# W and its mask queued six pieces ahead, sparse mask in pairs, sums of x before sums of squares

**Profiler page.** The page is one execution under the profiler, slowest core; times in us unless marked ns, Lnnn a source line. Parts: engine busy times, 40 slices in busy tenths (PEclk is TensorE's granted clock), DMA queues, the critical chain, the costliest instruction groups (busy, mean ns, idle before and its releaser), DMA issues.

```text
span 1162.1 us, 14431 instructions; the slowest of 8 cores (1158.0 to 1162.1 us)
## 1 busy us (share of the span) xinstructions
PE 1123.1 (97%) x5172; PEld 566.6 (49%) x5172; DVE 761.1 (65%) x540; ACT 444.5 (38%) x378; POOL 366.7 (32%) x388
## 2 busy tenths in 40 slices
PE   4779999999989999999999999999999999999998
PEld 1234444445545555555555555555555555555554
DVE  0003111118997999999998787877878787887811
ACT  0000000004435755746546362635364545445230
POOL 3101111111686823515324141414151423223131
PEclk9979999999999999999999999999999999999999
DMA  8999999999989859476485646555555647372100
GB/s 135 186 179 193 200 183 190 183 179 174 206 196 170 159 142 172 106 158 120 103 158 116 132 100 135 107 120 100 119 113 105 128 91 146 72 161 66 37 19 28
DMA packets 45574, 156.47 MB, mean 135 GB/s; under 512 B 5312, under 2 KB 5312, under 8 KB 37440
## 3 DMA queue, kind: packets, MB, share of 16 engines
q0 software_dynamic: 22176, 113.29, 56.9%
q1 hardware_dynamic: 23328, 42.26, 11.7%
HBM read 245.74 MB, written 16.78 MB: 226 GB/s over the span
## 4 chain that ended last, share of the span: by engine, by line
PE 77%; DMA 12%; POOL 4%; issue 3%; DVE 2%; ACT 1%; POOLq 0%; DVEq 0%; ACTq 0%
PE ps L252 30%; PE ps L248 30%; PE ps L308 13%; DMA w1r<-w_in 8%; DMA WmT<-W_in 4%; POOL WmT L722 2%; PE ps L236 1%; DVE S L368 1%; PE ps L331 1%; ACT w1r L540 1%; PE ps L229 1%; PE ps L293 0%; POOL yb L731 0%; POOL yb L728 0%; POOL aux L739 0%
## 5 line engine op out<-in xcount | busy, mean ns | idle before, releaser
L368 DVE TENSOR_REDUCE S<-w1r 128x128 f32<-128x4096 f32 x80 | 352.6, 4412 | 16.0 <-ACT w1r L540 15.8
L248 PE MATMUL ps<-Ab,w2T 128*128 128x512 bf16 x864 | 327.5, 379 | 0.0
L252 PE MATMUL ps<-WmT,w2T 128*128 128x512 bf16 x864 | 327.5, 379 | 0.0
L308 PE MATMUL ps<-w2T,w1r 128*128 128x512 bf16 x832 | 182.8, 382 | 5.1 <-DMA w1r<-w_in 5.0
L540 ACT ACTIVATE w1r<-xi 128x4096 f32<-128x4096 bf16 x16 | 58.0, 3622 | 309.7 <-DMA xi<-x_in 260.4
L354 DVE TENSOR_TENSOR Ab<-ps,aux 128x512 bf16<-128x512 f32 x32 | 20.1, 684 | 222.4 <-PE ps L308 217.5
L540 ACT ACTIVATE w1r<-w2T 128x4096 f32<-128x4096 bf16 x32 | 115.9, 3623 | 90.7 <-DVE S L368 90.7
L248 PE MATMUL ps<-Ab,xi 128*128 128x512 bf16 x384 | 145.5, 379 | 0.0
L252 PE MATMUL ps<-WmT,xi 128*128 128x512 bf16 x384 | 145.5, 379 | 0.0
L248 PE MATMUL ps<-Ab,w1r 128*128 128x512 bf16 x384 | 145.5, 379 | 0.0
L252 PE MATMUL ps<-WmT,w1r 128*128 128x512 bf16 x384 | 145.5, 379 | 0.0
(11 more groups left out here) (80 smaller groups left out, 1062.8 us busy)
## 6 DMA issues: line engine op xcount, KB each, us to landing
w1r<-w_in POOLq DMA_DIRECT2D x64, 512.0 KB, 22.6
w2T<-x_in POOLq DMA_DIRECT2D x32, 1024.0 KB, 10.6
w1r<-x_in POOLq DMA_DIRECT2D x16, 1024.0 KB, 10.3
aux<-xres_in SPq DMA_DIRECT2D x64, 256.0 KB, 3.8
out_t<-aux SPq DMA_DIRECT2D x64, 256.0 KB, 5.7
xi<-x_in POOLq DMA_DIRECT2D x15, 1024.0 KB, 10.5
aux<-sm_in SPq DMA_DIRECT2D x32, 256.0 KB, 15.7
w2T<-w_in POOLq DMA_DIRECT2D x8, 512.0 KB, 32.6
```

What stands on the lines that cost most here:

```text
L248: m = t.matmul(unit_bank(y_unit(i))[:, :], xc(i, c), Ab32[:, c, :], start=(c == 0), stop=(c == SC - 1))
L252: m = t.matmul(unit_bank(f_unit(i))[:, :], xc(i, c), WmT32[:, c, :], start=(c == 0), stop=(c == SC - 1))
L308: i = t.matmul(ps[(b % 2) * 4 + j][:, :], w1s[:, n % 8, dd, j * 128:(j + 1) * 128], w2T32[:, d, :], start=(d == 0), stop=(d == SC - 1))
L368: v.tensor_reduce(dst, src.rearrange("p (h k l) -> p k h l", h=8, l=4), AX.XY, ALU.add).then_inc(read, 1)
```

**Old kernel.**

| what | before |
|---|---|
| median of 3 runs | 1166.39 us (1164.87, 1166.39, 1187.29) |
| the profiled execution, its span | 1163.61 us, 1162.1 us |
| spans of the 8 cores | 1158.0 to 1162.1 us |
| granted TensorE clock, by core | 0.991 to 0.995 |
| TensorE busy (PE) | 1123.1 us (97%) |
| VectorE busy (DVE) | 761.1 us (65%) |
| ScalarE busy (ACT) | 444.5 us (38%) |
| GpSimd busy (POOL) | 366.7 us (32%) |
| moved by DMA | 156.47 MB, mean 135 GB/s |

**Task.**

```python
xn = _layernorm(x, axis=-1)                       # x: 2 x 4096 x 4096 f32, 8192 rows
attn = jnp.einsum('ds,td->st', w1, w2) * sparse_mask
y = jnp.einsum('bds,st->bdt', xn, attn) + b2
ffn = jnp.einsum('bsh,oh->bso', xn, W * mask.astype(W.dtype))
out = x + jax.nn.gelu(y, approximate=False) + ffn
```

**Change tried.** The loads of the sparse mask go in pairs of chunks (16 of 512 KB in place of 32 of 256 KB). Six slots hold pieces of the mask of W, three of them in `ta`, `tb` and `tv` (buffers of terms that ScalarE writes later, and now only after the masks there are used). Six pieces of W are issued ahead of the first mask product, with x tile 6 in the middle; pieces 6 and 7 and x tile 7 follow after the first two. The residual tiles 4 and 5 are loaded first, after 12 masked chunks instead of 24. The sum of x of tiles 1 to 7 is taken ahead of the sum of its squares.

```diff
-        fms = aux.ap().bitcast(BF16)
+        fms = [aux.ap().bitcast(BF16)[:, 0:2048], aux.ap().bitcast(BF16)[:, 2048:4096],
+               aux.ap().bitcast(BF16)[:, 4096:6144], ta.ap().bitcast(BF16),
+               tb.ap().bitcast(BF16), tv.ap().bitcast(BF16)]
...
-            x_sums(0)
-            squares_sum(0)
-            for j in range(1, 4):
-                statistics(j)
+            for j in range(4):
+                x_sums(j)
+                squares_sum(j)
             group_first(0)
-            statistics(4)
-            statistics(5)
+            for j in (4, 5):
+                x_sums(j)
+                squares_sum(j)
             group_moments(0)
             group_scales(0)
-            statistics(6)
-            statistics(7)
+            for j in (6, 7):
+                x_sums(j)
+                squares_sum(j)
...
+                if i == 0:
+
+                    s.wait_ge(w_mask, 20)
...
                     s.wait_ge(small_ev, 4)
+                    s.wait_ge(w_mask, 24)
...
             def w_load(q):
-                if q < 3:
+                if q >= 6:
+                    g_.wait_ge(w_mask, 4 * (q - 5))
+                elif q < 3:
                     g_.wait_ge(a_ev, 32)
-                else:
-                    g_.wait_ge(w_mask, 4 * (q - 2))
...
-            w_load(0)
-            w_load(1)
-            w_load(2)
+            for q in range(3):
+                w_load(q)
+            x_load(6)
+            for q in range(3, 6):
+                w_load(q)
             for q in range(NQ):
                 mask(q)
-                if q + 3 < NQ:
-                    w_load(q + 3)
-                if q == 0:
-                    x_load(6)
-                elif q == 2:
+                if q < 2:
+                    w_load(q + 6)
+                if q == 1:
                     x_load(7)
...
-            def mask_load(k):
-                if k >= 6:
-                    sy.wait_ge(a_ev, k - 5)
-                sy.dma_start(out=auxs(k), in_=sm_in[k * 128:(k + 1) * 128, :]
-                             ).then_inc(sm_ld[k % 6], 16)
+            def mask_load(h):
+
+                if h >= 3:
+                    sy.wait_ge(a_ev, 2 * h - 4)
+                at = h % 3 * 2 * TS
+                sy.dma_start(out=aux[:, at:at + 2 * TS], in_=sm_in[h, :, :]
+                             ).then_inc(sm_ld[h % 3], 16)
...
-                    sy.wait_ge(w_mask, (28, 28, 32, 32, 24, 24)[i])
+                    sy.wait_ge(w_mask, (28, 28, 32, 32, 12, 12)[i])
...
-            for i in range(6):
+            for i in (4, 5, 0, 1, 2, 3):
                 residual_load(i)
```

More of the change, by code:

```diff
@@ L38, in build_program @@
     b2_in = nc.dram_tensor("b2_in", [128, TS], F32, kind="ExternalInput").ap()
-    sm_in = nc.dram_tensor("sm_in", [D, TS], F32, kind="ExternalInput").ap()
+    sm_in = nc.dram_tensor("sm_in", [SC // 2, 128, 2 * TS], F32, kind="ExternalInput").ap()
     W_in = nc.dram_tensor("W_in", [NQ, 128, 2048], F32, kind="ExternalInput").ap()
@@ L87, in build_program @@
         w1_ld = [sem(f"w1_ld{i}") for i in range(8)]
-        sm_ld = [sem(f"sm_ld{i}") for i in range(6)]
+        sm_ld = [sem(f"sm_ld{i}") for i in range(3)]
         x_half = sem("x_half")
         x_ld = [sem(f"x_ld{i}") for i in range(XS)]
-        W_ld = [sem(f"W_ld{i}") for i in range(3)]
-        fm_ld = [sem(f"fm_ld{i}") for i in range(3)]
+        W_ld = [sem(f"W_ld{i}") for i in range(NQ)]
+        fm_ld = [sem(f"fm_ld{i}") for i in range(6)]
         xr_ld = [sem(f"xr_ld{i}") for i in range(6)]
@@ L352, in a_evacuate @@
                 v.wait_ge(a_mm, k + 1)
-                v.wait_ge(sm_ld[k % 6], 16 * (k // 6 + 1))
+                v.wait_ge(sm_ld[k // 2 % 3], 16 * (k // 6 + 1))
                 v.tensor_tensor(Ab32[:, k, :], ps[(k // 4 % 2) * 4 + k % 4][:, :], auxs(k),
@@ L704, in w_load @@
             def w_load(q):
-                if q < 3:
+                if q >= 6:
+                    g_.wait_ge(w_mask, 4 * (q - 5))
+                elif q < 3:
                     g_.wait_ge(a_ev, 32)
-                else:
-                    g_.wait_ge(w_mask, 4 * (q - 2))
-                g_.dma_start(out=fms[:, (q % 3) * 2048:(q % 3 + 1) * 2048],
-                             in_=fm_in[q, :, :]
-                             ).then_inc(fm_ld[q % 3], 16)
+                g_.dma_start(out=fms[q % 6][:, 0:2048],
+                             in_=fm_in[q, :, :]).then_inc(fm_ld[q % 6], 16)
                 g_.dma_start(out=WmT[:, q * 2048:(q + 1) * 2048],
-                             in_=W_in[q, :, :]
-                             ).then_inc(W_ld[q % 3], 16)
+                             in_=W_in[q, :, :]).then_inc(W_ld[q], 16)
             def mask(q):
-                g_.wait_ge(W_ld[q % 3], 16 * (q // 3 + 1))
-                g_.wait_ge(fm_ld[q % 3], 16 * (q // 3 + 1))
+                g_.wait_ge(W_ld[q], 16)
+                g_.wait_ge(fm_ld[q % 6], 16 * (q // 6 + 1))
                 for k in range(4):
                     w = WmT32[:, 4 * q + k, :]
-                    at = (q % 3) * 2048 + k * 512
-                    g_.tensor_tensor(w, w, fms[:, at:at + 512], ALU.mult).then_inc(w_mask, 1)
+                    g_.tensor_tensor(w, w, fms[q % 6][:, k * 512:(k + 1) * 512],
+                                     ALU.mult).then_inc(w_mask, 1)
             def bias(i):
@@ L825, in sync_program @@
             sy.wait_ge(w1_used, 6)
-            for k in range(SC):
-                mask_load(k)
+            for h in range(SC // 2):
+                mask_load(h)
             sy.wait_ge(x_ld[2], 16)
@@ L885 @@
             "b2_in": np.ascontiguousarray(np.broadcast_to(b2[cs:cs + TS], (128, TS))),
-            "sm_in": np.ascontiguousarray(sm[:, cs:cs + TS]),
+            "sm_in": np.ascontiguousarray(sm[:, cs:cs + TS].reshape(
+                SC // 2, 2, 128, TS).transpose(0, 2, 1, 3)).reshape(SC // 2, 128, 2 * TS),
             "W_in": chunked(Wf[cs:cs + TS, :]),
```

**Predicted.** TensorE was taken to bound the kernel, 1123 of 1162 us busy. From about 1165 us, perhaps 4 us of waits and gaps would go, 3 us counted as kept, the pairs nothing: 1162 us, range 1157 to 1167.

**Effect.** New time over old: 0.9959, so close to no change.

| what | before | after |
|---|---|---|
| undisturbed executions, first comparison | 1164.87, 1165.42, 1166.39 us | 1159.92, 1160.68, 1161.36 us |
| ratio of these, with its 95% interval | 1 | 0.9959 [0.9943, 0.9975] |
| median of all 7 executions | 1186.34 us | 1181.89 us |
| span of the profiled execution, slowest core | 1162.1 us (core 5) | 1159.1 us (core 6) |
| spans of the 8 cores | 1158.0 to 1162.1 us | 1155.2 to 1159.1 us |

The change makes the kernel about 4.8 us faster (0.41% of 1165.6 us). The median of all executions is set, after the change, by executions in which one die was granted a lower clock (0.93 to 0.97), the kernel before shows times of the same kind, and the ratio compares the others.

The account below looks back on a forecast made before the run.

Parts of the forecast that it names:

- Where the time could come from: Early products with masked W, about 300 to 352 us: TensorE waits 3.4 us in three places, which the change can reach.
- What sets the pace there: Masking of W: GpSimd's pieces start 6.7 us apart through load issues; the last two wait 2.88 us more for their transfer.
- 4 us for the stage: Early products with masked W: TensorE's waits of 3.4 us go, with small gaps around them perhaps 4 us.
- What is lost behind it: Statistics, terms and evacuations behind the early products: TensorE may wait there for banks, so 3 us are kept.
- The time, and the base of the sum: Whole kernel: from about 1165 us to 1162 us, range 1157 to 1167; within 2% given 0.95.
- The pairs of the sparse mask: Sparse mask loads: same bytes moved ahead of evacuations that wait for TensorE, so nothing gained.
- The strongest way to the other side: Masking of W: delayed fourth piece, TensorE waits 5 us per piece for several, later statistics add; 1190 us; slower given 0.03.

**Why the prediction had the mechanism right, and which of its terms failed.**

The cause of the measured outcome (a gain of about 4.8 us): six pieces of W queued ahead take away TensorE's waits for masked W in the early products, and the fall of the clock behind the longest of them. On the slowest core of the kernel before that stage lasted 47.1 us, on the slowest core after the change 41.6 us. The sums of x first are what lets this stay: W ahead without them kept only 2.1 us (ratio 0.9982), because TensorE then waited 1.4 to 3.5 us for a bank; the sums and the pairs without W ahead showed no gain (0.9990, interval 0.9980 to 1.0001). That the sums make this difference rests on the bank's wait, which falls to 0.4 to 0.9 us on every core when they are added to W ahead; the times of the two, on two chips, don't separate them (0.9964 [0.9931, 0.9998] with the sums, 0.9982 [0.9973, 0.9991] without).

- **Where the time could come from.** The forecast named the stretch from 300 to 352 us and its 3.4 us of waits, and the change took exactly these. Right.
- **What sets the pace there.** It named GpSimd, whose pieces start 6.2 to 6.7 us apart because loads are issued between them, and the late seventh piece. Both count, the second more than it was told: of 3.4 us on the slowest core, 2.00 came from the late piece. With six pieces queued but x tile 7 in front of the seventh, that piece came 5.79 us late for GpSimd and TensorE waited 2.1 to 4.1 us (by core), though GpSimd issued only the loads of two pieces between its products.
- **The term that failed in the sum: 4 us for the stage.** It gave 5.5 us on the slowest core. The 3.4 us of waits were counted, and 0.6 us for small gaps (0.4 us as measured), but the clock was put at nothing: behind the 2.00 us wait it was granted 0.57 of full speed for 4 us, where ten products took 3.84 us instead of 2.15 us. That is 1.7 us. The 40 slices of the profile's page don't show it, since the slice there still reads 9 for the clock; the row of that stretch does. The fall was on one core of eight, the slowest. On average over the cores the stage gave 2.9 us (44.6 to 41.7 us); the metric takes the slowest core.
- **What is lost behind it.** One microsecond was taken off for a chain of statistics that might not keep up. The chain was named rightly, and so was x tile 7 as what delays it, but the sums of x first made good all of it: the waits for banks that VectorE releases are 0.4 to 0.8 us by core before and 0.4 to 0.7 us after, and 1.4 to 3.5 us with W ahead and the old order. So the microsecond was taken off for nothing.
- **The time, and the base of the sum.** 1162 us was predicted; the three executions that the ratio compares took 1159.92 to 1161.36 us, a gain of 4.8 us against 3 (ratio 0.9959 [0.9943, 0.9975]; 3 us of 1165 would be 0.9974, inside the interval at its end). The sum starts from about 1165 us, though one of the three times that it could start from was 1187.29 us, and it put nothing for that. This step failed by more than any other: the median of all seven executions came out at 1181.89 us, 14.9 us above the range of 1157 to 1167 us, and that of the kernel before at 1186.34 us. The change has no part in that, since the two medians lie 4.5 us apart, about the gain.
- **The pairs of the sparse mask** were put at nothing, and no effect of theirs is shown: with pairs 0.9945 [0.9907, 0.9982], without 0.9964 [0.9931, 0.9998], on one chip. These times don't exclude a gain of about 2 us; the waits for w1 and the spans of the cores are alike.
- **The strongest way to the other side** was W's fourth piece behind x tile 6. That piece did land 0.26 us late for GpSimd, but TensorE, which entered the stage 5.9 us after GpSimd's first product (308.24 against 302.37 us) and needs 5.2 us for a piece (41.6 / 8), came to it at about 323.8 us (an estimate, three pieces later), 3.7 us after GpSimd had started on it at 320.12 us, and nothing of the delay arrived there.

**What to carry to other kernels.**

Where one engine prepares what another consumes, look at the order of the transfers as well as at the depth of the queue: each item has its own latest landing (here that of W's seventh piece comes before that of x tile 7), and a transfer moved out of one engine's way can stand in another's. Moving the load of x tile 7 behind W without deeper queues cost 7 us, moving it ahead of W's last pieces with them cost nearly the whole gain. When a TensorE wait of 2 us or so is to be taken away, read the granted clock of the stretch behind it, core by core, and add what it costs.

**What the hardware showed that was not expected.**

**A tiny VectorE instruction held up by GpSimd's products.** A product of two 4-element operands in SBUF takes 0.16 us when nothing is in its way. In the kernel before it took 4.86 us:

```profile
331.67 4.86 DVE L445 TENSOR_TENSOR stt<-stt 128x4 f32<-128x4 f32 x1
```

It ended at 336.53 us, with GpSimd's piece of four products (332.02 to 336.51 us), and took 4.86 to 4.88 us on all eight cores. With the load of x tile 7 moved behind W, three pieces ran without a gap and the same instruction took 13.8 us on seven of eight cores. Reductions over 4096 elements of one operand ran beside GpSimd unchanged (4.40 to 4.42 us). The page "SBUF — State Buffer" of the Trainium skill (Who interferes with whom) says that VectorE instructions with two SBUF inputs contend with GpSimd instructions that read SBUF, that the port they share is an exclusive lock, and that `tensor_reduce` never contends on trn2. The traces agree that such products wait and reductions don't; casts with one SBUF input were held too. The page speaks of one instruction's length; here the wait lasted through four, and through twelve, instructions of the other engine.

The kernel after isn't free of it. There the instruction above took 0.43 us in the middle of GpSimd's products, but an earlier one (a product or a cast of 32 elements, 0.18 to 0.19 us when free) was held 4.40 to 5.02 us, by core, to the end of GpSimd's second piece. On the slowest core:

```profile
308.08 5.02 DVE L411 TENSOR_TENSOR Rr<-R 128x32 f32<-128x32 f32 x1
```

GpSimd's piece there ran from 308.54 to 313.04 us. In all traces here the casts, and the products with both operands in SBUF, that began 0.20 to 0.46 us ahead of a run of GpSimd's products ended with that run; those that began 0.54 to 0.75 us ahead escaped. Of those that began inside a run some ended with it, others after about one GpSimd product or less. No run took this contention apart, so what decides it is open.

**The clock fell after some waits of 2 to 3 us and not after others.** On the slowest core of the kernel before it fell after one wait of 2.00 us, in a stage that was otherwise full but for 1.4 us, to pairs of products 0.85 us apart instead of 0.43 us. With x tile 7 ahead of W's last pieces it fell again, by the same spacing, on six cores, after waits of 2.65 to 4.15 us, but not on the other two, after 2.11 and 2.78 us. With the pairs and the sums alone it fell after 2.53 us on one core and not after 2.11 us on another. So the length of the one wait doesn't decide it alone, and no run here shows what does.
